# First attention: half of the block-diagonal keys made by ScalarE instead of VectorE

**Trace summary.** One profiled execution on the slowest core, in us unless ns is written; L12 is line 12 of the kernel. 1 busy time (PEld: TensorE's weight loads), 2 busy tenths in 40 slices (PEclk: granted clock), 3 DMA queues, 4 the chain that ended last, 5 costly groups with the idle time before them and its releaser, 6 DMA issues.

```text
span 1014.0 us, 21415 instructions
## 1 busy us (share of the span) xinstructions
PE 956.1 (94%) x8312; PEld 802.4 (79%) x8312; DVE 596.8 (59%) x972; ACT 451.3 (45%) x990; POOL 411.4 (41%) x572
## 2 busy tenths in 40 slices
PE   6999998988999999999999999999997999999986
PEld 4777776866789888899988998888996876778754
DVE  5999994767534444334464344443357648999851
ACT  3566763248543333333344333333323244666543
POOL 2243356875366234334156342343317722443320
PEclk9999999999999999999999999999999997999978
DMA  8100000310021111011101111110100100000000
GB/s 293 32 22 2 2 1 22 112 53 2 1 69 38 47 52 52 22 50 36 54 17 53 40 49 47 52 52 21 42 27 11 43 1 1 2 7 6 13 6 16
DMA packets 24146, 37.13 MB, mean 37 GB/s; under 512 B 4432, under 2 KB 16528, under 8 KB 23824
## 3 DMA queue, kind: packets, MB, share of 16 engines
q1 hardware_dynamic: 24080, 36.23, 11.4%
HBM read 35.17 MB, written 1.05 MB: 36 GB/s over the span
## 4 chain that ended last, share of the span: by engine, by line
PE 71%; DVE 14%; issue 5%; ACT 5%; POOL 4%; DMA 1%; DVEq 0%; ACTq 0%; POOLq 0%; SPq 0%
PE ps L1252 17%; PE ps L757 12%; PE ps L1269 9%; PE ps L1905 6%; PE ps L1311 6%; PE ps L1287 3%; PE ps L855 3%; DVE sb L634 2%; PE ps L1297 2%; DVE sb L628 2%; PE ps L2058 1%; PE ps L1983 1%; DVE sb L2350 1%; ACT sb L1692 1%; PE ps L269 1%
## 5 line engine op out<-in xcount | busy, mean ns | idle before, releaser
L804 POOL TENSOR_TENSOR sb<-sb 128x256 fp32r<-128x256 f32 (+1 forms) x128 | 101.4, 792 | 286.0 <-DMA sb<-in_heads_a 151.5
L1252 PE MATMUL ps<-sb 128*128 128x512 f32 x768 | 187.8, 396 | 1.0 <-issue 1.0
L1252 PEld LDWEIGHTS ps<-sb 128*128 128x128 f32 x768 | 139.5, 188 | 33.0 <-ACT sb L1385 3.1
L757 PE MATMUL ps<-sb 128*128 128x256 f32 x1152 | 149.0, 286 | 1.2 <-DVE sb L901 1.1
L757 PEld LDWEIGHTS ps<-sb 128*128 128x128 f32 x1152 | 141.4, 191 | 4.5 <-issue 2.6
L806 POOL TENSOR_TENSOR sb<-sb 128x256 fp32r<-128x256 f32 (+1 forms) x128 | 116.7, 912 | 10.1
L1482 DVE SCALAR_TENSOR_TENSOR sb<-ps,sb 128x512 fp32r<-128x512 f32 x64 | 45.1, 746 | 96.3 <-ACT sb L1418 96.3
L1269 PE MATMUL ps<-sb 128*128 128x256 f32 x768 | 99.2, 285 | 0.4 <-DVE sb L1450 0.4
L1269 PEld LDWEIGHTS ps<-sb 128*128 128x128 f32 x768 | 95.0, 191 | 3.0 <-issue 0.9
L1462 DVE TENSOR_REDUCE sb<-ps 128x8 f32<-128x520 f32 x32 | 22.4, 700 | 126.6 <-PE ps L1287 126.6
L1905 PE MATMUL ps<-sb 128*128 128x128 f32 (+2 forms) x576 | 87.7, 308 | 9.3 <-ACT sb L2208 6.4
(11 more groups left out here) (215 smaller groups left out, 1660.5 us busy)
## 6 DMA issues: line engine op xcount, KB each, us to landing
sb<-in_heads_a SPq DMA_DIRECT2D x32, 386.0 KB, 3.0
sb<-in_heads_c SPq DMA_DIRECT2D x16, 256.0 KB, 3.7
sb<-in_heads_b SPq DMA_DIRECT2D x32, 128.0 KB, 3.0
sb<-in_mlp_a SPq DMA_DIRECT2D x16, 128.5 KB, 2.1
sb<-in_mlp_b SPq DMA_DIRECT2D x16, 128.0 KB, 2.0
sb<-in_w_r SPq DMA_DIRECT2D x1, 2048.0 KB, 7.6
sb<-in_encT SPq DMA_DIRECT2D x1, 1024.0 KB, 7.3
sb<-in_ctx SPq DMA_DIRECT2D x1, 1024.0 KB, 7.1
```

What stands on the lines that cost most here:

```text
L757: last = pe.matmul(m.acc(t), lhsT[x], rhs[w], start=opens and n == 0, stop=False, skip_group_check=True)
L804: pool.tensor_tensor(high, src, one, ALU.mult).then_inc(*G.did(name + "_high", u))
L1252: last = pe.matmul(m.ps[u][:, c, :], m.w_parts[u][w][:, (KD * q + k) * P:(KD * q + k + 1) * P], rows[x][:, k, c * 512:(c + 1) * 512], star ...
```

**Starting point.**

| what | value |
| --- | --- |
| median of 3 runs | 1012.68 us (1005.13 to 1013.59) |
| the profiled execution's own time | 1015.81 us |
| span in the profile | 1014.0 us |
| PE (TensorE matmul) busy | 956.1 us, 94% |
| DVE (VectorE) busy | 596.8 us, 59% |
| ACT (ScalarE) busy | 451.3 us, 45% |
| POOL (GpSimd) busy | 411.4 us, 41% |

**Task.**

```python
def attention(q, k, v, mask):
    scores = jnp.einsum('bhqd,bhkd->bhqk', q, k) / jnp.sqrt(jnp.float32(HD))
    scores = scores * mask - 10000.0 * (1.0 - mask)
    probs = jax.nn.softmax(scores, axis=-1)
    return jnp.einsum('bhqk,bhkd->bhqd', probs, v)
...
    ln_out = layernorm(hidden_states, ln1_s, ln1_b)
    qkv = ln_out @ w_qkv + b_qkv
    q, k, v = jnp.split(qkv, 3, axis=-1)
    ctx = merge_heads(attention(split_heads(q), split_heads(k), split_heads(v), ltor_mask))
    attn_out = ctx @ w_ao + b_ao
    x = hidden_states + attn_out
    ln_out = layernorm(x, ln2_s, ln2_b)
    q = ln_out @ w_q + b_q
    kv = encoder_states @ w_kv + b_kv
    k, v = jnp.split(kv, 2, axis=-1)
    ctx = merge_heads(attention(split_heads(q), split_heads(k), split_heads(v), cross_mask))
```

**Patch.** ScalarE gets a new step in each slot: for the second group of heads, four activations, one a head, that read the keys from PSUM and write scale times keys plus bias, where the scale is the head's mask column and the bias the key bias times that mask. Those masked biases are worked out once, by two small VectorE operations in slot 0. The step stands in ScalarE's order after the rows of the MLP and ahead of the context. VectorE keeps the first group, as one operation, and waits for ScalarE's step before it.

```diff
--- before.py
+++ after.py
@@ -503,6 +503,19 @@
         last.then_inc(*done["qT"].did(i))
 
     @of_item
+    def keys(i):
+
+        act.wait_ge(*done["k"].at(i))
+        act.wait_ge(m.s_masks, 1)
+        if i >= 2:
+            act.wait_ge(*done["scores"].at(i - 2))
+        for h in range(HB):
+            bias = HB * ATTN0.index(ITEMS[i][0]) + h
+            last = act.activation(m.kdiag[i % 2][:, 1, h, :], m.x1[:, P:2 * P], ACT.Identity,
+                                  bias=m.key_bias[:, bias:bias + 1], scale=m.headmask[:, h:h + 1])
+        last.then_inc(*m.own_act.did("keys", i))
+
+    @of_item
     def values(i):
         act.wait_ge(*done["v"].at(i))
         if i >= 3:
@@ -555,6 +568,7 @@
         values(slot - 1)
         rows(slot)
         mlp_rows(slot - 3)
+        keys(slot)
         if slot == SLOTS - 1:
             for u in range(STREAMS):
                 gelu_rows(act, ph, m, ACT.Gelu_apprx_tanh, u, 0, 0)
@@ -606,12 +620,10 @@
         vec.wait_ge(*done["k"].at(i))
         if i >= 2:
             vec.wait_ge(*done["scores"].at(i - 2))
-        for f in range(KD):
-            last = vec.scalar_tensor_tensor(
-                out=m.kdiag[i % 2][:, f, :, :], in0=bc(m.x1[:, f * P:(f + 1) * P], 1, [P, 4, P]),
-                scalar=m.col("bk_" + ITEMS[i][0], f), in1=bc(m.headmask[:, :], 2, [P, 4, P]), op0=ALU.add,
-                op1=ALU.mult)
-        last.then_inc(*done["kdiag"].did(i))
+        vec.wait_ge(*m.own_act.at("keys", i))
+        vec.scalar_tensor_tensor(
+            out=m.kdiag[i % 2][:, 0, :, :], in0=bc(m.x1[:, 0:P], 1, [P, 4, P]), scalar=m.col("bk_" + ITEMS[i][0], 0),
+            in1=bc(m.headmask[:, :], 2, [P, 4, P]), op0=ALU.add, op1=ALU.mult).then_inc(*done["kdiag"].did(i))
 
     def probs(i):
         return m.p0[i % 2][:, :].rearrange("p (n t) -> p n t", t=S)
@@ -679,9 +691,13 @@
         row_variance(slot - 3)
         multiplied(slot - 1)
         if slot == 0:
+            vec.wait_ge(m.s_head, 16)
+            for n, kind in enumerate(ATTN0):
+                vec.tensor_scalar(m.key_bias[:, HB * n:HB * (n + 1)], m.headmask[:, :], m.col("bk_" + kind, 1), None, ALU.mult)\
+                    .then_inc(*m.own_vec.did("key_bias", n))
+            vec.wait_ge(*m.own_vec.at("key_bias", len(ATTN0) - 1))
             masks(0)
             vec.wait_ge(m.s_masks, 1)
-            vec.wait_ge(m.s_head, 16)
         if slot == 4:
             masks(1)
             vec.wait_ge(m.s_masks, 2)
@@ -2558,6 +2574,7 @@
         m.encT, m.ctx = sb([P, KD, B * S]), sb([P, TILES, D])
 
         m.ident, m.headmask, m.headsum = sb([P, P]), sb([P, HB]), sb([P, P])
+        m.key_bias = sb([P, HB * len(ATTN0)])
 
         m.hT = sb([P, KD, B * S])
         m.colbuf, m.rowbuf, _ = sb([P, NCOL]), sb([P, len(ROWS), D]), None
```

**Effect.** The edit cost 0.69% of the run time.

The changed kernel took 1017.86 us (median of 20 runs, 1012.71 to 1022.49), the kernel before 1010.00 us (20 runs, 1004.72 to 1016.46). The ratio is 1.0069, 95% interval 1.0047 to 1.0091: slower by about 7 us, 4.7 to 9.2.

A forecast was written before the change was run, and what follows sets the result against it. VectorE was taken to bound the first attention before, and TensorE's keys, ScalarE and the output projection after. Adding 5, 1 and 0.7 us to 1012.7 gave about 1019, lowered to 1018.5 us for possible absorption; range 1010 to 1024.

The forecast's parts named there:

- VectorE bounds the stage before, but an operation less on it brings no gain: First attention: VectorE busy 23.99 of 25 us; removing 0.7 us in each of 16 items would naively bring 11 us, not expected.
- Four activations of this form take about 1.55 us: ScalarE's new key step: one activation with column scale and bias took 0.81 us for two, so four take about 1.55.
- The output projection moves by 0.85 us and the next scores come 0.5 us later than before: Slot shown: projection moves from 115.55 to 116.4, next scores to 117.4; period about 8.8 us instead of 8.31.
- Ten slots without the extra row norms lose 0.5 us each, 5 us: First attention: ten slots without extra row norms, each +0.5 us from the later output projection, +5 us in all.
- Five slots with row norms lose 0.2 us each, 1 us: Five item slots where VectorE had about 0.8 us more to do: the chains nearly tie, +0.2 us each, +1.
- The first item costs 0.7 us more, as both engines work in series and two small operations are new: First item, empty pipeline: both engines in series and two new small operations cost about +0.7 us.
- The sum: Whole kernel: +5, +1 and +0.7 us on 1012.7 give about 1019; 1018.5 said, as slots may absorb some.
- Later stages shift whole: After the first attention: later stages move by the full delay, with no further gain or loss.

**Why the prediction was right.**

The main cause: four activations, 1.50 us together, stand on ScalarE between TensorE's keys and ScalarE's context copy. The copy releases the output projection, and TensorE, which works in order, runs the next item's scores only behind it. The slot of the first attention is closed by this chain instead of by VectorE, and a self slot takes 9.19 us instead of 8.57. With ScalarE's activations added alone, writing a spare tile and with VectorE doing all its old work unheld, a self slot took 9.32 us and the kernel 1.0045 times as long as before (1.0012 to 1.0079); so the load on ScalarE is enough to make the kernel slower. Of the 5.4 us by which the last item's scores come later, most is this; about 1 us, in the first item and the last slot, was there only in the kernel in which VectorE is also held until ScalarE is done.

Point by point:

- *VectorE bounds the stage before, but an operation less on it brings no gain.* The first half was right: with the second group's keys left out on VectorE alone, a self slot fell from 8.57 to 8.02 us and the kernel took 0.9929 times as long (0.9895 to 0.9964). The second half too: given ScalarE's load, the kernel with VectorE relieved took 1.0069 times the time of before, and the one without relief 1.0045; their intervals overlap. In 12 of the 13 slots from item 2 on, the one without relief was longer only by the 0.12 to 0.15 us that its activations took longer. The relief of 0.7 us an item was worth about 7 us by itself and nothing in these slots beside the new load.
- *Four activations of this form take about 1.55 us.* They took 1.50. The Trainium skill, "ScalarE: Activation LUTs", section "What ACT_TABLE_LOAD costs", has an activation at 186 ns plus 0.833 ns an element, 93 ns more for each pointer operand, and back-to-back activations overlapping by 93 ns: an estimate of 1.64 us for four of 128 elements with columns for scale and bias. The trace agrees where they read SBUF (1.65 us, in the run with ScalarE's load alone); reading PSUM they took 1.50 us.
- *The output projection moves by 0.85 us and the next scores come 0.5 us later than before.* The mechanism is in the trace. The prediction read it from a slot that makes keys of cross attention: there the projection now starts 7.77 us behind the scores instead of 6.98, and the slot takes 8.83 us instead of 8.31, 0.52 more. VectorE's keys end 8.08 us behind the scores instead of 8.20, 0.12 us earlier where 0.25 was forecast. In a self slot the projection waits 0.85 us for the context copy, where it waited for none before, the scores follow it at once (57.21 to 58.27), and the slot takes 0.62 us more. Its keys on TensorE wait 0.3 us for ScalarE's copy of the normalised rows in both kernels (0.30 and 0.29). Before, VectorE closed the slot and this wait was hidden; now it is part of the chain that closes it.
- *Ten slots without the extra row norms lose 0.5 us each, 5 us.* This term was sized too large. From one start of the scores to the next they lost 3.3 us in sum. Eight lost 0.22 to 0.62 us each, 3.9 in all; the slot read for the prediction was among the shortest of before, and two others of its kind had 8.56 and 8.60 us before and 8.83 and 8.82 after. The very first got 0.58 us shorter, since it has no context copy or projection yet for ScalarE to delay, and VectorE's relief counts. In another one VectorE prepares the second mask: the kernel before had 9.27 us there, and after the change it has 9.19, as its neighbours.
- *Five slots with row norms lose 0.2 us each, 1 us.* They lost 1.4: +0.56, -0.05, -0.06, +0.23 and +0.76. Of the last, only 0.09 is there with ScalarE's load alone (9.04 us before, 9.13 with the load alone, 9.80 after the change).
- *The first item costs 0.7 us more, as both engines work in series and two small operations are new.* Its scores start at 14.02 us instead of 13.31, but this number mixes two things. TensorE starts the first keys at a time that differs between executions (9.07 to 10.55 us in the six traces). From there to the scores it took 2.76 us before and 3.64 after, 0.88 more; with ScalarE's load alone it took 3.30. So the work in series does cost something; about 0.3 us of it is there only where VectorE is held until ScalarE is done. The two small operations cost nothing: VectorE had done them and the mask by 8.25 us, before TensorE started the keys at 10.38.
- *The sum.* The prediction's three parts make 6.7 us, which it took down to 5.8. The measured ones give 3.3 + 1.4 + 0.7 = 5.4 us at the last item's scores, and the MLP starts 5.4 us later. The runs say 7 us, 4.7 to 9.2. That the forecast of 1018.5 us came within 1 us of the measured 1017.86 is partly luck: it started from 1012.7 us, the median of three runs, where twenty gave 1010.0, and this made up for a rise that was sized too small.
- *Later stages shift whole.* Neither shown nor excluded. In the two traces the distance grew from 5.4 us at the MLP to 7.2 at the recurrent block. But in between, the kernels with the keys behind the copy, with VectorE's relief alone and with two heads on ScalarE took 1.5 to 2.6 us longer too than the one trace of before, even the second, in which ScalarE has no new work; so this growth need not come from the change.

The rival that a reader of the waits would put first, VectorE held until ScalarE is done (8.3 us of new waits), costs little of the time. Without that wait, but with ScalarE's load, 12 of the 13 slots from item 2 on were as long, but for the slower activations. Only the last slot was shorter, 9.13 us against 9.80. There the kernel with the wait starts TensorE's keys 5.39 us behind the scores instead of 4.77, after a later normalisation of rows for the MLP (3.97 us behind the scores instead of 3.12). A likely reason, not tested: VectorE, held for ScalarE, had started the next item's statistics only 0.84 us ahead of the scores instead of 1.87, and GpSimd, which treats them first, came later to the rows for the MLP. The wait can't simply be dropped: both engines read the same bank of PSUM, and the Trainium skill, "PSUM — Partial Sum Buffer", section "PSUM bank collisions raise a hardware error", says that two engines on one bank at once raise an error, two readers included. No run here shows that, and keys split over two banks were not tried.

Nor is it a mere matter of where in ScalarE's order the keys stand. With ScalarE's keys behind the context copy the projection was early again, but the kernel took 1.0138 times as long (1.0083 to 1.0194), because then VectorE's half, at the end of the keys, came too late. Halving ScalarE's share to two heads (0.81 us) brought a self slot to 8.51 us and the kernel to 0.9969 (0.9937 to 1.0001): about as fast as before, perhaps a little faster.

**What to carry to other kernels.**

An engine that is 96% busy closes the stage, but the next chain may lie right behind it: here 0.55 us of an 8.57 us slot. Before work moves to an engine with free time, look where in its order the work would stand, what it would then start behind, and which steps after it release the busy engines; a mean load of 62% says nothing on that. When two new waits of the same size appear, as here 7.8 and 8.3 us, only a run that has one without the other tells which one costs the time, and read slot by slot it also tells where.

**What the runs showed of the hardware.**

In three of the six profiled executions TensorE's granted clock dipped for a few microseconds early in the stage. With ScalarE's load alone it was 0.61 from 21.5 to 23 us and 0.63 from 23 to 26 us; in the kernel before it was 1.00 in both. At 0.50 it is the lower of the two levels, 1.2 GHz, as in this stretch of the kernel with two heads on ScalarE:

```profile
core 0: us, PE busy (x) PEld busy (x) DVE busy (x) ACT busy (x) POOL busy (x), PEclk, DMA share, GB/s
21.50:23.00 1.50, 1.50 (x12) 1.07 (x6) 0.95 (x1) 0.60 (x1) 0.71 (x2) 0.50 1.13 332
```

The eight matmuls of one step (L381) took 1.96 us in the first of these executions and 1.09 us at full clock. Ahead of the dip TensorE had stood idle 1.90 us; but in the kernel before it stood idle 2.18 us at the same place with no dip, and in the kernel with VectorE's relief alone 2.17 us with one. So a gap of this length came with the dip in some executions and without it in others. With ScalarE's load alone the slot in which it fell took 10.93 us and the next one 9.33, so it cost 1.6 us.
